# A graph-network cell on one core: half of the embedding blocks loaded transposed, adjacency blocks loaded singly, four direct groups for six

## The chip, the cores and the metric

The kernel runs on one core of one Trainium2 chip. The metric is the device time of one execution in microseconds (us), the median of several. The core has five engines with queues of their own (TensorE or PE, VectorE or DVE, ScalarE or ACT, GpSimd or POOL, SyncE or SP) and 16 DMA engines that they share.

## The reference

One step of a gated graph cell on 2048 graphs of 50 nodes, hidden size 128, float32. Each node's state is a row of an embedding table with 12,501 rows.

```python
hidden = emb[items]                                              # (2048, 50, 128)
input_in  = A[:, :, :50] @ (hidden @ w_in.T + b_in) + b_iah
input_out = A[:, :, 50:] @ (hidden @ w_out.T + b_out) + b_oah
gi = concat([input_in, input_out]) @ w_ih.T + b_ih
gh = hidden @ w_hh.T + b_hh
r, z = sigmoid(gi_r + gh_r), sigmoid(gi_z + gh_z)
new = tanh(gi_n + r * gh_n)
out = new + z * (hidden - new)
```

## The kernel before

The work has two stages. All linear maps of `hidden` depend on the vocabulary row alone, so the **table stage** computes them once per row and stores in HBM a table with rows of 768 floats: 128 for `in`, 128 for `out`, 384 for `gh`, and 128 of the embedding itself. The **group stage** then takes 5 graphs (250 nodes, two halves of 125) at a time, 410 groups, gathers their table rows, and does the aggregation with the adjacency, the gates and the blend.

The table stage goes through 49 tiles of 256 embedding rows. SP loads a tile into one of 6 slots of `emb_rows` (`load_emb`); PE transposes it into a PSUM bank (`transpose_emb`, one entry ahead); ACT rounds it into `emb_high`; DVE subtracts the low part into `emb_low` (`split_emb`); PE multiplies with the weights in three terms (`linear`, 12 matmuls); DVE adds the bias into the slot of `rows` (`rows_of`, two instructions); ACT copies the embedding beside it and issues the store of 768 KB two tiles later (`store_rows`). ACT and DVE wait for the store of the tile that had the slot last, so a tile cannot overtake the store 6 tiles behind it.

Among the tiles stand `DIRECT` (6) **direct entries**: groups 0 to 5, whose embedding rows are gathered straight from `emb` by POOL (two gathers for each group) and whose table rows are computed in place, not stored. They have a place at entry 13 and every 7th entry after it. So there are 55 entries. After all stores of the table have landed, POOL issues the gathers from the table for group 6, 7 and so on, and PE has groups 0 to 5 to work on meanwhile.

In the group stage PE's order is: aggregate groups 0 and 1, mark the banks, gates of group 0, then for each group aggregate the one two ahead and do its own gates. So the aggregation of group 4 comes after the gates of groups 0 and 1, that of group 6 after the gates of 0 to 3.

Each engine runs its own program in the order of the code, with semaphores between them. DMAs are issued from SP's, ACT's and POOL's queues. SP's order in the table stage is: the loads of the tiles, and behind the load of tile 20 (`ADJ_AT`) the 18 loads of the first nine groups' adjacency in one piece. PE begins with `sum_const`, four matmuls on the gate weights `w_all`, loaded by SP; their result goes into the bias.

Of the kernel before, what the change touches and what calls it, by code (L numbers as in the profile page):

```python
# [30 lines left out]
TABLE_SLOTS = 6  # L31
# [3 lines left out]
ADJ_AT = 20  # L35
BANK = 512
DIRECT, DIRECT_AT, DIRECT_STEP = 6, 13, 7
# [44 lines left out]

def entry_of(t):
    return next(i for i in range(t, ENTRIES) if direct_at(i) is None and tile_at(i) == t)
# [6 lines left out]
def build(nc, adjacency, items, emb, identity, w_tab, w_ih, b_tab, b_ih, b_agg, out):  # L91
# [3 lines left out]
    with ExitStack() as ctx:  # L95
# [6 lines left out]
        def sem(name):  # L102
            return ctx.enter_context(nc.semaphore(name))
# [25 lines left out]
        emb_rows = sbuf("emb_rows", [128, TABLE_SLOTS, 2, HIDDEN])  # L129
        emb_high = sbuf("emb_high", [HIDDEN, 2, TABLE_TILE], f32r)  # L130
# [35 lines left out]
        emb_split = sem("emb_split")  # L166
        state_copied = sem("state_copied")
# [31 lines left out]

        def agg_view(s):  # L200
            at = (s % AGG_BANKS) * BANK
            return agg_ps[:, at:at + 2 * GROUP].rearrange("p (m c) -> p m c", m=4)
# [4 lines left out]
        def _(sp):  # L207
            def load_emb(t):
                s, r = t % TABLE_SLOTS, t // TABLE_SLOTS
                if r > 0:  # L210
                    sp.wait_ge(state_copied, t - TABLE_SLOTS + 1)
                    sp.wait_ge(emb_transposed, entry_of(t - TABLE_SLOTS) + 1)
                sp.dma_start(emb_rows[:, s, :, :], emb_v[t]).then_inc(emb_loaded[s], 16)  # L213

            def load_adj(r, s):
                slot = (s // TRIO) % ADJ_SLOTS
                for half in range(2):
                    at = 0
                    for b, (low, high) in enumerate(SPANS[half]):
                        sp.dma_start(adj[low:high, slot, half, b, :],  # L220
                                     adjacency[r * (BODY // TRIO) + s // TRIO, half, at:at + high - low])\
                            .then_inc(adj_loaded[slot], 16)
                        at += high - low
# [31 lines left out]
        def _(pool):  # L255
            pool.iota(lane[:, :], [[0, 1]], base=0, channel_multiplier=1).then_inc(lane_ready, 1)
# [9 lines left out]
            pool.wait_ge(index_ready, 1)  # L266
            load_index(0, 0)
            pool.wait_ge(near_index_ready, 1)
            pool.sem_inc(gathers_begun, 1)
            for g in range(DIRECT):  # L270
# [30 lines left out]
        def _(pe):  # L301
# [9 lines left out]
            def transpose_emb(i):  # L311
# [5 lines left out]
                if i >= 2:  # L317
                    pe.wait_ge(emb_split, i - 1)
                at = (i % 2) * BANK
# [5 lines left out]
            def linear(i):  # L325
                pe.wait_ge(emb_split, i + 1)
# [17 lines left out]
            transpose_emb(1)  # L344
# [72 lines left out]
        def _(act):  # L417
            act.dma_start(w_tab_sb[:, :], w_tab).then_inc(tab_weights_loaded, 16)
            act.dma_start(bias_tab[:, :], b_tab.partition_broadcast(128)).then_inc(biases_loaded, 16)
            act.dma_start(bias_ih[:, :], b_ih.partition_broadcast(128)).then_inc(biases_loaded, 16)  # L420
# [10 lines left out]
            for i in range(ENTRIES):  # L431
                at = (i % 2) * BANK
                act.wait_ge(emb_transposed, i + 1)
                if i >= 2:
                    act.wait_ge(linear_done, 2 * (i - 1))
                nc.scalar.activation(emb_high[:, i % 2, :], agg_ps[:, at:at + TABLE_TILE], ACT.Copy)\  # L436
                    .then_inc(emb_high_ready, 1)
                if direct_at(i) is None:
                    t = tile_at(i)
                    s = t % TABLE_SLOTS  # L440
                    if t >= TABLE_SLOTS:
                        act.wait_ge(row_stored[s], 16 * (t // TABLE_SLOTS))
                    nc.scalar.activation(rows[:, DIRECT + s, :, H_AT:ROW], emb_rows[:, s, :, :], ACT.Copy)\
# [3 lines left out]
                    if t == ADJ_AT:  # L447
# [59 lines left out]
        def _(dve):  # L507
# [10 lines left out]
            def split_emb(i):  # L518
                at = (i % 2) * BANK
                dve.wait_ge(emb_high_ready, i + 1)  # L520
                nc.vector.tensor_tensor(emb_low[:, i % 2, :], agg_ps[:, at:at + TABLE_TILE],
# [11 lines left out]
            split_emb(1)  # L533
# [19 lines left out]
            for i in range(ENTRIES):  # L553
                t = tile_at(i)
                if i == ADJ_AT + 6:
                    split_weights()
# [3 lines left out]
                if i + 2 < ENTRIES:  # L560
                    split_emb(i + 2)
# [119 lines left out]
```

## Time and profile before

| | |
|---|---|
| median of 3 runs | 1425.79 us (1425.74 to 1427.54) |
| the profiled execution's own time | 1425.66 us |
| its span | 1423.8 us |
| PE busy | 1397.7 us, 98% of the span |
| DVE, ACT, POOL busy | 79%, 71%, 60% |
| moved by DMA | 472.16 MB, mean 332 GB/s |

The profile is of one execution. Its time is 1.9 us above its span, and 0.1 us under the median, so a change of the span is read as a change of the median. Busy time says which engine has work, not which one sets the end. "PEclk" is the granted clock of TensorE as a share of full speed, and "DMA share" the mean busy share of the 16 DMA engines.

### The profile page before, as it was taken

How to read it: one execution, taken by the hardware profiler on the slowest of the kernel's cores; microseconds unless marked ns; L12 is line 12 of the kernel's file. 1: busy time of each engine (PE TensorE's matmuls, PEld its weight loads, DVE VectorE, ACT ScalarE, POOL GpSimd, SP SyncE). 2: the span in 40 equal slices, each digit the busy share in tenths (PEclk: the TensorE clock that was granted, in tenths of full speed). 3: DMA queues.
4: the chain of work that ended last, by engine and by line, in shares of the span. 5: the costliest groups of instructions: out<-in, count | busy, mean ns of one | idle time of the engine just before them, and what ended most of it. 6: DMA issues, size and time to landing. Idle time of an engine off the chain costs nothing.

```text
span 1423.8 us, 29678 instructions
## 1 busy us (share of the span) xinstructions
PE 1397.7 (98%) x8980; PEld 1394.4 (98%) x8980; DVE 1125.7 (79%) x2022; ACT 1010.7 (71%) x2159; POOL 847.8 (60%) x863
## 2 busy tenths in 40 slices
PE   7799999999999999999999999999999999999998
PEld 6799999999999999999999999999999999999998
DVE  6698777877877787787787777778778777777877
ACT  2233877777777777777777777777777777777776
POOL 4000766666666666666666666666666666666660
PEclk9899999999999999999999999999999999999999
DMA  7998999999999999999999999999999999999993
GB/s 286 364 379 353 335 376 340 337 337 337 336 332 334 335 332 343 330 332 338 338 333 337 333 329 337 340 333 331 339 334 333 332 336 328 337 343 330 336 339 110
DMA packets 166758, 472.16 MB, mean 332 GB/s; under 512 B 31360, under 2 KB 81984, under 8 KB 166720
## 3 DMA queue, kind: packets, MB, share of 16 engines
q0 software_dynamic: 65104, 319.00, 65.2%
q1 hardware_dynamic: 94128, 113.30, 24.7%
q10 hardware_dynamic: 7488, 39.39, 6.9%
q8 instruction: 20, 0.33, 0.1%
q14 instruction: 18, 0.15, 0.0%
HBM read 379.29 MB, written 92.27 MB: 331 GB/s over the span
## 4 chain that ended last, share of the span: by engine, by line
PE 97%; SPq 2%; DMA 1%; DVE 1%; ACT 0%; issue 0%; ACTq 0%
PE gate_ps L394 60%; PE agg_ps L377 29%; PE gate_ps L336 6%; SPq L220 1%; PE agg_ps L322 1%; DMA w_all<-w_ih 0%; PE gate_ps L307 0%; DMA emb_rows<-emb 0%; DVE rows L542 0%; DVE diff L606 0%; DVE result L612 0%; DVE clamped L571 0%; PE gate_ps L360 0%; DVE new L587 0%; SPq L213 0%
## 5 line engine op out<-in xcount | busy, mean ns | idle before, releaser
L293 POOL DMA_INDIRECT rows<-table,near_index x808 | 822.2, 1018 | 502.5 <-issue 213.7
L394 PE MATMUL gate_ps<-w_high,x_high 128*125 128x384 f32 x1640 | 593.6, 362 | 1.1 <-ACT gate_ps L465 1.1
L394 PE MATMUL gate_ps<-w_high,x_low 128*125 128x384 f32 x1640 | 554.8, 338 | 0.0
L394 PE MATMUL gate_ps<-w_low,x_high 128*125 128x384 f32 x1640 | 551.0, 336 | 0.0
L377 PE MATMUL agg_ps<-adj,rows 125*128 125x150 f32 x3280 | 485.4, 290 | 0.0
L377 PEld LDWEIGHTS agg_ps<-adj,rows 125*128 125x128 f32 x3280 | 463.5, 189 | 0.0
L457 ACT ACTIVATE x_high<-agg_ps 128x500 fp32r<-128x500 f32 x410 | 244.2, 596 | 163.7 <-PE agg_ps L377 162.8
L475 ACT ACTIVATE rz<-gate_ps 125x512 f32<-125x512 f32 x410 | 244.9, 597 | 144.3 <-PE gate_ps L394 143.0
L587 DVE TENSOR_TENSOR new<-rz,rows 125x256 f32<-125x256 f32 x410 | 174.6, 426 | 193.6 <-ACT rz L475 183.4
L579 DVE TENSOR_TENSOR x_low<-agg_ps,x_high 128x500 fp32r<-128x500 f32 x410 | 278.9, 680 | 46.7 <-ACT x_high L457 6.0
L394 PEld LDWEIGHTS gate_ps<-w_high,x_high 128*125 128x125 f32 x1640 | 304.9, 186 | 1.4 <-DVE x_low L579 1.4
L394 PEld LDWEIGHTS gate_ps<-w_low,x_high 128*125 128x125 f32 x1640 | 305.1, 186 | 0.0
L394 PEld LDWEIGHTS gate_ps<-w_high,x_low 128*125 128x125 f32 x1640 | 302.7, 185 | 0.0
L463 ACT ACTIVATE gate_ps<-rows 125x512 f32<-125x512 f32 x410 | 239.6, 584 | 0.5 <-PE gate_ps L360 0.5
L591 DVE TENSOR_TENSOR new<-gate_ps,new 125x256 f32<-125x256 f32 x410 | 173.9, 424 | 14.1
L480 ACT ACTIVATE new<-new 125x256 f32<-125x256 f32 x410 | 171.7, 419 | 8.0 <-DVE new L591 6.5
L612 DVE TENSOR_TENSOR result<-diff,new 125x512 f32<-125x512 f32 x205 | 145.1, 708 | 17.9 <-DMA out<-result 0.9
L465 ACT ACTIVATE gate_ps<-bias_gate 125x256 f32<-125x256 f32 x410 | 151.3, 369 | 0.0
L599 DVE TENSOR_TENSOR diff<-rows,new 125x512 f32<-125x512 f32 x205 | 139.7, 682 | 1.0 <-ACT new L480 1.0
L606 DVE TENSOR_TENSOR diff<-diff,rz 125x512 f32<-125x512 f32 x205 | 140.3, 685 | 0.0
L542 DVE TENSOR_TENSOR rows<-gate_ps,bias_tab 128x640 f32<-128x640 f32 x110 | 89.5, 823 | 3.1 <-PE gate_ps L336 1.8
L436 ACT ACTIVATE emb_high<-agg_ps 128x256 fp32r<-128x256 f32 x55 | 21.3, 387 | 88.6 <-PE agg_ps L322 88.6
(40 smaller groups left out, 461.5 us busy)
## 6 DMA issues: line engine op xcount, KB each, us to landing
out<-result SPq DMA_DIRECT2D x205, 256.0 KB
adj<-adjacency SPq DMA_DIRECT2D x548, 75.0 KB
table<-rows ACTq DMA_DIRECT2D x49, 768.0 KB, 5.1
rows<-table,near_index POOLq DMA_INDIRECT x808, 6.0
adj<-adjacency SPq DMA_DIRECT2D x274, 37.5 KB
emb_rows<-emb SPq DMA_DIRECT2D x49, 128.0 KB, 4.7
item<-items POOLq DMA_DIRECT2D x1, 432.0 KB, 5.7
w_all<-w_ih SPq DMA_DIRECT2D x1, 384.0 KB, 6.9
```

What stands on the lines that cost most here:

```text
L293: pool.indirect_dma_start(out=rows[:, slot, q, :], out_offset=None, in_=table, in_offset=bass.IndirectOffsetOnAxis(ap=near_index[:, part, ...
L377: last = nc.tensor.matmul(agg_ps[:, at:at + 3 * NODES], rows[0:HALF, slot, q, n * HIDDEN:(n + 1) * HIDDEN], adj[0:HALF, adj_slot, q, :, co ...
L394: last = nc.tensor.matmul(pair[0:HALF, q * BANK:q * BANK + GATES * HIDDEN], x[:, x_slot, 2 * n + q, 0:HALF], w[:, n, :], start=False, stop ...
L457: nc.scalar.activation(x_high[:, s % X_SLOTS, :, 0:HALF], agg_view(s), ACT.Copy)\
L463: nc.scalar.activation(halves(pair, 0, 2 * HIDDEN), rows[0:HALF, s % ROW_SLOTS, :, GH_RZ:GH_N], ACT.Copy)
L465: nc.scalar.activation(halves(pair, 2 * HIDDEN, 3 * HIDDEN), bias_gate[0:HALF, None, 2 * HIDDEN:3 * HIDDEN].to_broadcast([HALF, 2, HIDDEN] ...
L475: nc.scalar.activation(rz[0:HALF, s % TAIL_SLOTS, :, :], halves(gate_ps[s % PAIRS], 0, 2 * HIDDEN), ACT.Sigmoid).then_inc(rz_ready, 1)
L480: nc.scalar.activation(new[0:HALF, s % TAIL_SLOTS, :, :], new[0:HALF, s % TAIL_SLOTS, :, :], ACT.Tanh)\
L579: nc.vector.tensor_tensor(x_low[:, s % X_SLOTS, :, 0:HALF], agg_view(s), x_high[:, s % X_SLOTS, :, 0:HALF].bitcast(f32), ALU.subtract)\
L587: nc.vector.tensor_tensor(new[0:HALF, at, :, :], rz[0:HALF, at, :, 0:HIDDEN], rows[0:HALF, s % ROW_SLOTS, :, GH_N:H_AT], ALU.mult)\
L591: nc.vector.tensor_tensor(new[0:HALF, at, :, :], halves(gate_ps[s % PAIRS], 2 * HIDDEN, 3 * HIDDEN), new[0:HALF, at, :, :], ALU.add).then_ ...
L612: nc.vector.tensor_tensor(result[0:HALF, at:at + 2, :, :], diff[0:HALF, at:at + 2, :, :], new[0:HALF, at:at + 2, :, :], ALU.add).then_inc( ...
```

## The change

- Every odd tile is loaded twice: in rows as before, for the copy of the embedding into the table, and from `emb_t`, a transposed copy of these tiles made on the host, into one of 4 slots of a new buffer `emb_cols`. PE no longer transposes odd tiles; ACT rounds them from `emb_cols`, and POOL, not DVE, subtracts the low part (`split_cols`). Even tiles and direct entries go as before.
- `TABLE_SLOTS` goes from 6 to 8 and `DIRECT` from 6 to 4; there are 53 entries.
- The 18 adjacency loads go singly, one behind each of the tile loads 10 to 27.
- `w_all` moves from SP's queue to ACT's, behind `w_tab`; the two bias loads move from ACT's queue to the head of POOL's.
- POOL's program of the table stage is now a loop over the entries. It holds the subtractions of the odd tiles and, at entry 5, the wait for the indices and the gathers of the direct groups.

```diff
-TABLE_SLOTS = 6
+TABLE_SLOTS = 8
-ADJ_AT = 20
+SPLIT_AT = 20
+COL_SLOTS = 4
+ADJ_FROM = 10
-DIRECT, DIRECT_AT, DIRECT_STEP = 6, 13, 7
+DIRECT, DIRECT_AT, DIRECT_STEP = 4, 13, 7
+def by_dma(i):
+    return direct_at(i) is None and tile_at(i) % 2 == 1
...
@@ sync: load_emb(t)
-                    sp.wait_ge(emb_transposed, entry_of(t - TABLE_SLOTS) + 1)
+                    sp.wait_ge(emb_transposed, transposed_to(entry_of(t - TABLE_SLOTS)))
+                if t % 2 == 1:
+                    k = t // 2
+                    if k >= COL_SLOTS:
+                        sp.wait_ge(cols_split, k - COL_SLOTS + 1)
+                    sp.dma_start(emb_cols[:, k % COL_SLOTS, :], emb_t[k]).then_inc(cols_loaded[k % COL_SLOTS], 16)
...
-            sp.dma_start(w_all[:, :, :], w_ih.rearrange("n k c -> k n c")).then_inc(gate_weights_loaded, 16)
             for t in range(1, TABLE_TILES):
                 load_emb(t)
-                if t == ADJ_AT:
+                if t == ADJ_FROM:
                     sp.wait_ge(zeroed, 2)
-                    for s in range(0, ADJ_SLOTS * TRIO, TRIO):
-                        load_adj(0, s)
+                k = t - ADJ_FROM
+                if 0 <= k < 6 * ADJ_SLOTS:
+                    load_block(0, k // 6 * TRIO, k % 6 // 3, k % 3)
...
@@ gpsimd
+            pool.dma_start(bias_ih[:, :], b_ih.partition_broadcast(128)).then_inc(biases_loaded, 16)
+            pool.dma_start(bias_tab[:, :], b_tab.partition_broadcast(128)).then_inc(biases_loaded, 16)
...
+            def split_cols(i):
+                pool.wait_ge(emb_high_ready, i + 1)
+                pool.tensor_tensor(emb_low[:, i % 2, :], cols_of(i), emb_high[:, i % 2, :].bitcast(f32),
+                                   ALU.subtract).then_inc(cols_split, 1)
...
+            for i in range(ENTRIES):
+                if by_dma(i):
+                    if i >= 2:
+                        pool.wait_ge(linear_done, 2 * (i - 1))
+                    split_cols(i)
+                if i == 5:
+                    pool.wait_ge(index_ready, 1)
+                    load_index(0, 0)
+                    pool.wait_ge(near_index_ready, 1)
+                    pool.sem_inc(gathers_begun, 1)
+                    for g in range(DIRECT):
+                        gather_direct(g)
...
@@ tensor
             def linear(i):
-                pe.wait_ge(emb_split, i + 1)
+                if by_dma(i):
+                    pe.wait_ge(cols_split, loaded_to(i))
+                else:
+                    pe.wait_ge(emb_split, transposed_to(i))
...
-                if i + 1 < ENTRIES:
+                if i + 1 < ENTRIES and not by_dma(i + 1):
                     transpose_emb(i + 1)
                 linear(i)
...
@@ scalar
+            act.dma_start(w_all[:, :, :], w_ih.rearrange("n k c -> k n c")).then_inc(gate_weights_loaded, 16)
...
-                nc.scalar.activation(emb_high[:, i % 2, :], agg_ps[:, at:at + TABLE_TILE], ACT.Copy)\
-                    .then_inc(emb_high_ready, 1)
+                nc.scalar.activation(emb_high[:, i % 2, :], cols_of(i), ACT.Copy).then_inc(emb_high_ready, 1)
...
@@ vector
-                if i + 2 < ENTRIES:
+                if i + 2 < ENTRIES and not by_dma(i + 2):
                     split_emb(i + 2)
```

Two places show how rows move. The first is POOL's program of the table stage. `rows<-emb,near_index` is a gather for a direct group, `rows<-table,near_index` one from the finished table, `emb_low<-emb_cols,emb_high` the new subtraction. Before:

```order
L256 IOTA lane 128x1
L257 MEMSET adj 128x5400
L258 MEMSET result 128x1024
L259 DMA item<-items 128x864
L262 COPY near_index<-index 128x24 [waits index_ready]
L272 DMA rows<-emb,near_index 128x128 [waits near_index_ready]
L272 DMA rows<-emb,near_index 128x128 x11
L293 DMA rows<-table,near_index 128x768 [waits row_stored4,row_stored3,row_stored5,row_stored2,row_stored0,row_stored1]
```

And of the change:

```order
L292 DMA item<-items 128x864
L301 TENSOR_TENSOR emb_low<-emb_cols,emb_high 128x256 [waits emb_high_ready]
L301 TENSOR_TENSOR emb_low<-emb_cols,emb_high 128x256 [waits emb_high_ready,linear_done] x2
L295 COPY near_index<-index 128x24 [waits index_ready]
L306 DMA rows<-emb,near_index 128x128 [waits near_index_ready]
L306 DMA rows<-emb,near_index 128x128 x7
L301 TENSOR_TENSOR emb_low<-emb_cols,emb_high 128x256 [waits emb_high_ready,linear_done] x21
L340 DMA rows<-table,near_index 128x768 [waits row_stored5,row_stored4,row_stored6,row_stored3,row_stored7,row_stored2,row_stored0,row_stored1]
```

The eight gathers now stand between the subtractions of tiles 5 and 7; before, nothing on POOL was needed by the tiles. The second place is SP's queue around the first adjacency loads. Before:

```order
L213 DMA emb_rows<-emb 128x256 [waits emb_transposed,state_copied] x15
L220 DMA adj<-adjacency 64x300 [waits zeroed]
L220 DMA adj<-adjacency 64x300
L220 DMA adj<-adjacency 32x300 x2
L220 DMA adj<-adjacency 64x300 x4
L220 DMA adj<-adjacency 32x300 x2
L220 DMA adj<-adjacency 64x300 x4
L220 DMA adj<-adjacency 32x300 x2
L220 DMA adj<-adjacency 64x300 x2
L213 DMA emb_rows<-emb 128x256 [waits emb_transposed,state_copied] x28
```

And of the change, from the load of tile 9 on:

```order
L240 DMA emb_cols<-emb_t 128x256 [waits cols_split,emb_transposed,state_copied]
L241 DMA emb_rows<-emb 128x256
L241 DMA emb_rows<-emb 128x256 [waits emb_transposed,state_copied]
L247 DMA adj<-adjacency 64x300 [waits zeroed]
L240 DMA emb_cols<-emb_t 128x256 [waits cols_split,emb_transposed,state_copied]
L241 DMA emb_rows<-emb 128x256
L247 DMA adj<-adjacency 64x300
L241 DMA emb_rows<-emb 128x256 [waits emb_transposed,state_copied]
L247 DMA adj<-adjacency 32x300
```

Between two tile loads there is now one adjacency load instead of a block of 18, and each odd tile has a second load, which waits for POOL's subtraction four odd tiles back.

## Rows read from the trace of the kernel before

**Rows 1.** Chain that ended last, by line, share of the span.

```profile
PE gate_ps L394 60%; PE agg_ps L377 29%; PE gate_ps L336 6%; SPq L220 1%; PE agg_ps L322 1%; DMA w_all<-w_ih 0%; PE gate_ps L307 0%; DMA emb_rows<-emb 0%; DVE rows L542 0%; DVE diff L606 0%; DVE result L612 0%; DVE clamped L571 0%; PE gate_ps L360 0%; DVE new L587 0%; SPq L213 0%
```

**Rows 2.** Table of windows over the table stage; columns stand in its first line.

```profile
core 0: us, PE busy (x) PEld busy (x) DVE busy (x) ACT busy (x) POOL busy (x), PEclk, DMA share, GB/s
0.00:2.30 2.30, 0.00 (x0) 0.00 (x0) 0.17 (x1) 0.13 (x1) 1.65 (x6) 1.00 0.20 7
2.30:12.00 9.70, 3.63 (x8) 1.92 (x9) 1.64 (x4) 2.58 (x4) 4.78 (x3) 1.00 0.87 274
12.00:16.00 4.00, 4.00 (x27) 4.00 (x27) 3.77 (x7) 1.38 (x4) 0.00 (x0) 1.00 0.11 33
...
32.00:56.00 24.00, 24.00 (x171) 23.91 (x170) 23.71 (x37) 7.96 (x23) 6.07 (x7) 1.00 1.03 412
...
60.00:72.00 12.00, 5.59 (x25) 5.55 (x26) 2.67 (x5) 1.38 (x4) 0.00 (x0) 0.57 0.73 241
...
88.00:122.00 34.00, 34.00 (x242) 33.88 (x241) 33.65 (x52) 10.83 (x31) 0.00 (x0) 1.00 1.01 402
...
0.00:138.30 138.30, 118.85 (x797) 115.82 (x797) 113.84 (x179) 41.53 (x113) 18.02 (x21) 0.96 0.92 353
```

**Rows 3.** Groups by line, 0 to 140 us: count, busy us, mean ns.

```profile
L542 DVE TENSOR_TENSOR rows<-gate_ps,bias_tab 128x640 f32<-128x640 f32 x110 | 89.5, 823 | 3.1 <-PE gate_ps L336 1.8
...
L521 DVE TENSOR_TENSOR emb_low<-agg_ps,emb_high 128x256 fp32r<-128x256 f32 x55 | 22.8, 414 | 9.1 <-ACT emb_high L436 9.0
```

**Rows 4.** Timeline of PE late in the table stage: start, length, what.

```profile
124.20 0.38 PE L322 MATMUL agg_ps<-ident,emb_rows 128*128 128x128 f32 x2
...
126.19 0.38 PE L322 MATMUL agg_ps<-ident,emb_rows 128*128 128x128 f32 x2
```

**Rows 5.** DMA queues in 88 to 122 us: packets, MB, share.

```profile
q10 hardware_dynamic: 2148, 11.74, 84.8%
q1 hardware_dynamic: 2063, 1.87, 16.0%
```

**Rows 6.** DMA issues, 0 to 140 us: count, KB each, us to landing.

```profile
w_all<-w_ih SPq DMA_DIRECT2D x1, 384.0 KB, 6.9
...
bias_tab<-b_tab ACTq DMA_DIRECT2D x1, 320.0 KB, 4.5
```

**Rows 7.** Issue to landing of the table's stores, 38 to 44, 132 to 136 us.

```profile
DMA to landing us min/median/max: 8.3/8.4/8.5
...
DMA to landing us min/median/max: 3.2/3.3/3.4
```

**Rows 8.** Timeline of the start: first matmuls on `w_all`, rows of entry 3.

```profile
9.05 2.93 PE L307 MATMUL gate_ps<-w_all,spread 128*128 128x384 f32 x4 [3.48 <-DMA w_all<-w_ih]
...
19.54 1.70 DVE L542 TENSOR_TENSOR rows<-gate_ps,bias_tab 128x640 f32<-128x640 f32 x2
```

**Rows 9.** Timeline of POOL: direct gathers and the first gather from the table.

```profile
25.14 1.02 POOL L272 DMA_INDIRECT rows<-emb,near_index  x1 [0.91 <-POOL near_index L262]
26.47 0.94 POOL L272 DMA_INDIRECT rows<-emb,near_index  x1 [0.31 <-issue]
...
139.14 0.94 POOL L293 DMA_INDIRECT rows<-table,near_index  x1 [99.24 <-DMA table<-rows]
```

**Rows 10.** Timeline of PE behind its wait that ends at 66 us.

```profile
66.41 0.69 PE L322 MATMUL agg_ps<-ident,emb_rows 128*128 128x128 f32 x2 [8.72 <-DMA emb_rows<-emb]
...
66.75 0.61 PE L336 MATMUL gate_ps<-w_tab_high,emb_high 128*128 128x320 f32 x1
...
70.10 0.63 PE L322 MATMUL agg_ps<-ident,emb_rows 128*128 128x128 f32 x2
```

**Rows 11.** Timeline of PE at the start of the group stage.

```profile
133.90 2.20 PE L377 MATMUL agg_ps<-adj,rows 125*128 125x150 f32 x16
...
144.56 1.18 PE L377 MATMUL agg_ps<-adj,rows 125*128 125x150 f32 x8
```

**Rows 12.** DMA issues of the page, whole execution: gathers from the table, landing us.

```profile
rows<-table,near_index POOLq DMA_INDIRECT x808, 6.0
```

More of the change, by code:

```diff
@@ L80, in tile_at, with transposed_to, loaded_to @@
     return i - directs_before(i)
+def by_dma(i):
+    return direct_at(i) is None and tile_at(i) % 2 == 1
+def transposed_to(i):
+    return sum(not by_dma(k) for k in range(i + 1))
+def loaded_to(i):
+    return sum(by_dma(k) for k in range(i + 1))
 def entry_of(t):
@@ L88, in exists, with build @@
     return not isinstance(r, int) or r * BODY + s < GROUPS
-def build(nc, adjacency, items, emb, identity, w_tab, w_ih, b_tab, b_ih, b_agg, out):
+def build(nc, adjacency, items, emb, emb_t, identity, w_tab, w_ih, b_tab, b_ih, b_agg, out):
     f32, f32r, i32 = mybir.dt.float32, mybir.dt.float32r, mybir.dt.int32
@@ L166, in build @@
         emb_split = sem("emb_split")
+        cols_split = sem("cols_split")
+        cols_loaded = [sem(f"cols_loaded{s}") for s in range(COL_SLOTS)]
         state_copied = sem("state_copied")
@@ L198, in halves, with cols_of @@
             return pair[0:HALF, :].rearrange("p (q c) -> p q c", q=2)[:, :, low:high]
+        def cols_of(i):
+            if by_dma(i):
+                return emb_cols[:, tile_at(i) // 2 % COL_SLOTS, :]
+            at = ((transposed_to(i) - 1) % 2) * BANK
+            return agg_ps[:, at:at + TABLE_TILE]
         def agg_view(s):
@@ L211, in load_emb, with load_block @@
                     sp.wait_ge(state_copied, t - TABLE_SLOTS + 1)
-                    sp.wait_ge(emb_transposed, entry_of(t - TABLE_SLOTS) + 1)
-                sp.dma_start(emb_rows[:, s, :, :], emb_v[t]).then_inc(emb_loaded[s], 16)
+                    sp.wait_ge(emb_transposed, transposed_to(entry_of(t - TABLE_SLOTS)))
[4 more added lines that the diff above has]
+                    sp.dma_start(emb_cols[:, k % COL_SLOTS, :], emb_t[k]).then_inc(cols_loaded[k % COL_SLOTS], 16)
+                sp.dma_start(emb_rows[:, s, :, :], emb_v[t]).then_inc(emb_loaded[s], 16)
+            def load_block(r, s, half, b):
+                slot = (s // TRIO) % ADJ_SLOTS
+                low, high = SPANS[half][b]
+                at = sum(last - first for first, last in SPANS[half][:b])
+                sp.dma_start(adj[low:high, slot, half, b, :],
+                             adjacency[r * (BODY // TRIO) + s // TRIO, half, at:at + high - low])\
+                    .then_inc(adj_loaded[slot], 16)
             def load_adj(r, s):
-                slot = (s // TRIO) % ADJ_SLOTS
                 for half in range(2):
[L218 to L223, printed above, removed]
+                    for b in range(3):
+                        load_block(r, s, half, b)
             load_emb(0)
@@ L264, in load_index, with gather_direct @@
                     .then_inc(near_index_ready, 1)
[L266 to L270, printed above, removed]
+            def split_cols(i):
+                pool.wait_ge(emb_high_ready, i + 1)
+                pool.tensor_tensor(emb_low[:, i % 2, :], cols_of(i), emb_high[:, i % 2, :].bitcast(f32),
+                                   ALU.subtract).then_inc(cols_split, 1)
+            def gather_direct(g):
                 for q in range(2):
@@ L316, in transpose_emb @@
                     pe.wait_ge(rows_loaded[g], 32)
-                if i >= 2:
-                    pe.wait_ge(emb_split, i - 1)
-                at = (i % 2) * BANK
+                k = transposed_to(i)
+                if k > 2:
+                    pe.wait_ge(emb_split, k - 2)
+                at = ((k - 1) % 2) * BANK
                 for n in range(2):
@@ L663 @@
         "emb": emb,
+        "emb_t": emb.reshape(TABLE_TILES, 128, 2, HIDDEN)[1::2].transpose(0, 3, 2, 1).reshape(
+            TABLE_TILES // 2, HIDDEN, TABLE_TILE),
         "identity": np.eye(128, dtype=np.float32),
```

21 lines of the change are left out of this document (11 added, 10 removed).

## The prediction

> **What bounds the kernel now.** I read the chain that ended last first. PE's two group-stage lines hold 60% and 29% of it and the table's matmuls 6% [rows 1]: the group stage is PE from end to end, and the change leaves its instructions alone. So the question is when PE gets into it, which the windows of the first 138.3 us tell [rows 2]. At full clock an entry takes PE 1.99 us (126.19 less 124.20 [rows 4]) and DVE 2 x 0.823 + 0.414 = 2.06 us, slightly overlapped [rows 3]; both are full in the windows 32 to 56 and 88 to 122. But there the DMA share is 1.03 and 1.01 too, with 412 and 402 GB/s. This third column matters most. A share near 1 could be packets that merely take longer side by side, so I looked at the stores' landing: 3.3 us where nothing competes, 8.4 us in 38 to 44 [rows 7], which is a queue. A store takes 84.8% x 34 us / 11.74 MB x 0.786 MB = 1.93 us of all 16 engines, a tile load 16.0% x 34 / 1.87 x 0.131 = 0.38 us [rows 5]. Six tiles in seven entries are 6 x 2.31 / 1.03 = 13.5 us of DMA against 7 x 1.99 = 13.9 us of PE: the table stage is held by PE, DVE and DMA at once, with 0.4 us between them.
>
> Two holes stand out: 60 to 72 us, where PE waited 8.72 us for a tile queued behind 18 adjacency loads [rows 10] and the DMA share fell to 0.73, and 12 to 16 us, where the share is 0.11 because the six first tiles are in and no store is ready.
>
> **The end of the table stage.** The last store is issued at 135.0 and lands 3.3 us later, at 138.3 [rows 7]; POOL's first gather from the table starts at 139.14 [rows 9]. A group needs two, 1.25 us apart as the direct ones [rows 9], and one lands in 6.0 us [rows 12]: the first gathered group is there 0.84 + 1.25 + 6.0 = 8.1 us after the last store. PE begins aggregating at 133.90 and reaches the aggregation of group 4 at 144.56 [rows 11], 10.7 us later. Two groups at 3.13 us stand before group 6 (1424 us less 145 over 408 groups gives the same), so it comes at about 150.8, and its rows at 146.4: 4.4 us to spare. With four direct groups, the one that needs the table is group 4: PE wants it at 144.56 on the old clock, and it comes 8.1 us after the last store.
>
> **What the change does to PE and DVE.** Without its transposes an odd entry takes 12 matmuls; they took 70.10 less 66.75 = 3.35 us at half clock [rows 10], so 1.7 us at full, and the average entry 1.86 us. DVE loses every other subtraction: 1.85 us. Two entries go. All this would end the table's matmuls some 10 us sooner, if DMA followed.
>
> **What it does to DMA.** 24 more loads are 24 x 0.38 = 9.1 us; the least is the same at share 1.03, 8.9, the most by the window 60 to 72 (0.73 x 12 us / 2.9 MB, which is 3.0 us per MB) 9.5. Two direct groups fewer are 0.26 MB, at a load's price 0.7 us less. In 138.3 us the share was 0.92, so 127.2 us of work [rows 2]; it becomes 135.6, and at 1.03 takes 131.7 us. An odd tile and an even one now cost 2 x 1.93 + 3 x 0.38 = 5.0 us of share, 4.85 of time, against 3.7 of PE: DMA alone is the bound, and the eight slots let PE run ahead until it waits for stores.
>
> Not covered by work: the start (share 0.20 in 2.3 us: 1.8 us lost), the landing behind the last transfer (3.3 less 1.93: 1.4 us), and a new hole. The old holes fill: twelve loads instead of six stand at the start, and adjacency goes singly.
>
> **The new hole.** POOL's gathers come between the subtractions of tiles 5 and 7, and PE needs the second. Before, DVE finished entry 3's rows at 21.24 [rows 8], POOL had copied the indices at 24.2 (25.14 less the 0.91 us that the first gather waited), and issued a gather every 1.25 us (0.94 and 0.31 between them) from 25.14 on [rows 9]; the eighth would end at 25.14 + 7 x 1.25 + 0.95 = 34.9, 10.7 us after the copy. Now all is earlier: `w_all` on ACT's queue stands where `bias_tab` stood, which landed in 4.5 us against 6.9 [rows 6], so it is in at 6 to 7 instead of 9.05 [rows 8], 2.4 us gained, and two entries lack transposes (0.5 us). The copy ends at about 21.2, the last gather at 31.9. The subtraction itself is not in the trace; DVE's took 0.414 us and POOL's gather 0.95, I take 0.7. It shows in PE only above about 1.5 us (an entry less ACT's rounding), so later ones cost nothing. So entry 7 starts at about 32.5. PE is through entry 6 at about 25 (DVE owes it entry 4's rows and a subtraction, 2.06 us behind the indices, then 12 matmuls): it waits some 7.4 us. A wait of 8.72 before left half clock (1.2 for 2.4 GHz), so entry 7 takes 3.4 us, and with DVE's rows store 7 goes out at about 37. Till PE stopped, DMA got: the old first 16 us (0.46 + 8.4 + 0.4 = 9.3 us), six more loads (2.3), seven stores (13.5), ten loads (3.8), some adjacency (1.2), eight gathers (1.4): 31.5, which at 1.03 keeps it busy to 32.9. SP's queue stands too, at the transposed load of tile 15, which waits for that subtraction with the loads of 15 and 16 behind it; with those, four loads freed at 32.5 add 1.5. Then it is idle until store 7 moves at 38: about 4 us. The bounds are 0 (backlog covers it) and 7.4 (none). The biases at the head of POOL's queue push its memsets by a microsecond or two, and the first to need these is the adjacency load behind tile 10.
>
> **The sum.** Last store at 131.7 + 1.8 + 1.4 + 4 = 138.9 us, against 138.3: what the filled holes give, the loads and the new hole take. Rows of group 4 at 138.9 + 8.1 = 147.0, 2.4 us later than PE came to it before. PE is there long before that: with six stores still out (6 x 2.4 us) its last matmul is some 13 us ahead of the last store, it comes to group 4 at 136 to 137 and waits 10 us. Before, PE resumed at 66.41 at half clock, and 12 matmuls took 3.35 us [rows 10]; the 0.57 in 60 to 72 is 0.43 x 12 / 0.5 = 10.3 us at half, so it lasted to 70.3 at least [rows 2]. Some 4.2 us at half lose 2.1 us; the bounds are 0, if the clock holds, and twice that. So 1425.66 + 2.4 + 2.1 = **1430 us**, 0.3% over the median (the profiled execution is within 0.2 us of it). Differences under 0.2% (2.9 us) I call the same, about what runs of this kernel can tell.
>
> **Rivals.**
> - *DMA is not a bound* (faster). The shares are stretched, and the engines follow PE. The table's matmuls end at about 121 (resumed at 32.5, two entries partly at half clock, 44 at 1.88), the last store lands 4.4 us later as before, group 4 is there at 133.9, 10.7 us early: 1415. For: PE never waited for stores up to 56 us. Against: 49 stores, 61 loads and the adjacency, some 49 MB between 13 and 125.7 us less the hole, would need 450 GB/s, and landing rose to 8.4 us at 412.
> - *A deeper queue moves more* (same, or just faster). 402 GB/s stood with a short queue, 412 with a long one [rows 2]; eight slots make it longer, and another 10 to 20 GB/s take 131.7 x 10/422 to 20/432 = 3 to 6 us off: 1424 to 1427. Against: 32 to 56 us was a full queue already. The Trainium skill (DMA: Bandwidth & Descriptors, section Bandwidth) speaks for it: it gives 435 GB/s as the ceiling of the 16 engines, and by that the time would be about 1423, an estimate from the page; no row here reaches it.
> - *The two holes cancel* (same). The backlog covers POOL's gathers, or the clock holds while PE waits for group 4: 1430 less 2 to 4, so 1426 to 1428.
> - *Short packets cost more than bytes say* (slower). A load is 128 rows of 1 KB, and three in five tile DMAs are now loads, where it was one in two. If one costs 0.6 us in that mix, 73 x 0.22 = 16 us of work come on top, less the 4 us of the hole at best: 1442 to 1446. Against: 0.38 was measured in the mix. It decides from about 0.5 us.
>
> **How the numbers follow.** My case 0.50, own range 1425.5 to 1435; the holes cancel 0.20; a deeper queue 0.10; no bound 0.12; short packets 0.08. Of my case a fifth falls within 0.2%, of the deeper queue two fifths beyond it: slower 0.40 + 0.08 = 0.48, same 0.10 + 0.20 + 0.06 = 0.36, faster 0.12 + 0.04 = 0.16. The range goes from 1418, which leaves out most of the case without a bound, to 1438.
>
> **What would show it.** Right: PE idle some 7 us near 25 to 32 with POOL's gathers running; DMA share 1.02 or more from 42 to 135; stores landing in 10 us and more; PE waiting about 10 us for gathered rows of group 4, half clock behind. Wrong: shares under 0.95 with PE full (the first rival), last store before 135, or PE at half clock inside the table stage past 40 us.

## The result and the profile after

| | before | after |
|---|---|---|
| median | 1425.76 us (1425.11 to 1427.54, 6 runs) | 1431.62 us (1430.68 to 1432.74, 6 runs) |
| profiled execution, its span | 1425.66 us, 1423.8 us | 1430.68 us, 1428.9 us |
| ratio of the times | | 1.0038, 95% interval 1.0026 to 1.0050 |

The change made the kernel 0.4% slower. The spans differ by 5.1 us, the medians by 5.9. The first view is the same as in [rows 1], the chain that ended last, by line, of the page of the kernel after.

```profile
PE gate_ps L444 60%; PE agg_ps L427 29%; PE gate_ps L387 5%; DMA emb_rows<-emb 2%; DMA table<-rows 1%; POOL rows L306 1%; DMA bias_agg<-b_agg 0%; PE agg_ps L370 0%; DVE rows L592 0%; DMA rows<-table,near_index 0%; PE gate_ps L354 0%; DVE diff L656 0%; DVE result L662 0%; DVE spread L564 0%; DVE clamped L621 0%
```

PE's group-stage lines hold the same 60% and 29%. The table stage's matmuls fell from 6% to 5%, and in their place stand things that are not PE: 2% of two tile loads, 1% of a store, 1% of POOL's gathers. So again the question is when PE gets into the group stage, and the windows answer it; the columns are those of [rows 2].

```profile
core 0: us, PE busy (x) PEld busy (x) DVE busy (x) ACT busy (x) POOL busy (x), PEclk, DMA share, GB/s
...
12.00:16.00 4.00, 4.00 (x30) 4.00 (x29) 3.79 (x7) 1.20 (x4) 0.00 (x0) 1.00 0.60 213
...
32.00:42.00 10.00, 7.37 (x37) 7.37 (x38) 4.00 (x6) 1.42 (x4) 2.99 (x4) 0.66 0.64 217
...
56.00:72.00 16.00, 16.00 (x114) 15.96 (x113) 15.43 (x23) 6.57 (x19) 2.94 (x4) 1.00 1.03 412
72.00:88.00 16.00, 11.88 (x70) 11.34 (x70) 10.38 (x16) 3.32 (x9) 1.47 (x2) 0.86 1.04 411
88.00:122.00 34.00, 34.00 (x230) 33.84 (x229) 31.47 (x44) 12.34 (x35) 5.91 (x9) 0.97 0.99 388
122.00:136.00 14.00, 12.78 (x87) 12.22 (x86) 10.47 (x15) 5.16 (x13) 1.44 (x2) 1.00 1.02 422
```

Read the last three columns. The hole at 12 to 16 us, 0.11 before, has a share of 0.60, and 56 to 72 us, where 60 to 72 had 0.73, stands at 1.03. A new hole is there, 0.64 in 32 to 42 us: 3.6 of 10 us lost. From 56 us on the DMA engines are nearly as full as in the best windows of before, and at no more than the same 412 GB/s until 122 us, when few loads are left. They finish no sooner because there is more to move. The next two views are timelines (start, length, what, and in brackets the idle time ahead and what ended it), POOL's first.

```profile
22.93 0.20 POOL L295 COPY near_index<-index 128x24 int32<-128x24 int32 x1 [2.41 <-DVE index L624]
24.03 1.02 POOL L306 DMA_INDIRECT rows<-emb,near_index  x1 [0.90 <-POOL near_index L295]
...
32.88 0.94 POOL L306 DMA_INDIRECT rows<-emb,near_index  x1 [0.30 <-issue]
33.84 0.73 POOL L301 TENSOR_TENSOR emb_low<-emb_cols,emb_high 128x256 fp32r<-128x256 f32 x1
...
141.82 0.95 POOL L340 DMA_INDIRECT rows<-table,near_index  x1 [15.37 <-DMA table<-rows]
```

Eight gathers of 0.95 us with 0.30 between them stand from 24.03 to 33.82, and only then the subtraction of tile 7, which takes 0.73 us. The first gather from the table starts at 141.82, against 139.14 in [rows 9]. And PE, at the four places that matter:

```profile
8.56 2.90 PE L354 MATMUL gate_ps<-w_all,spread 128*128 128x384 f32 x4 [3.20 <-DVE spread L564]
...
34.63 0.64 PE L387 MATMUL gate_ps<-w_tab_high,emb_high 128*128 128x320 f32 x1 [6.42 <-POOL emb_low L301]
...
84.46 0.69 PE L370 MATMUL agg_ps<-ident,emb_rows 128*128 128x128 f32 x2 [4.07 <-DMA emb_rows<-emb]
...
147.65 2.37 PE L427 MATMUL agg_ps<-adj,rows 125*128 125x150 f32 x8 [6.08 <-DMA rows<-table,near_index]
...
152.78 1.19 PE L427 MATMUL agg_ps<-adj,rows 125*128 125x150 f32 x8
```

PE is held 6.42 us by POOL's subtraction (28.2 to 34.63), 4.07 us by a tile load (80.4 to 84.46), and 6.08 us by the rows of group 4. It comes to the aggregation of group 4 at 147.65 less 6.08, which is 141.57, and starts it at 147.65; [rows 11] had 144.56 with no wait. That is 3.1 us. Then group 4 takes 152.78 less 147.65 = 5.13 us instead of the 3.13 of a group at full clock, since PE runs at half clock after its wait (the granted clock is 0.50 of full speed, 1.2 GHz for 2.4, from 147.65 to 151.7): 2.0 us more. 3.1 + 2.0 is the 5.1 us of the span. The chain of waits, piece by piece (start, length, what), says what the rows waited for:

```profile
71.50 12.91 DMA emb_rows<-emb
...
113.57 13.34 DMA emb_rows<-emb
...
131.81 9.19 DMA table<-rows
...
143.08 4.53 DMA rows<-table,near_index
147.65 2.37 PE agg_ps L427 x8
```

The last store is issued at 131.81 and lands 9.19 us later, at 141.0; before it was issued at 135.0 and landed in 3.3 [rows 7]. PE, DVE and ACT are through with the table 3 us sooner, and the store stands in a queue for all of that and 2.7 us more. (Its issue hangs on a second late load, the one of 113.57, for which PE's weight load waited 0.40 us.)

### The profile page after: what moved, and what is told of

It reads as the page before. It is cut to its first block, busy times and chain, and to the rows that moved or that the text cites. A ratio compares the mean times of both kernels' runs of the same rounds, so it can differ in the third digit from the quotient of the medians.

```text
span 1428.9 us, 29575 instructions
## 1 busy us (share of the span) xinstructions
PE 1394.9 (98%) x8904; PEld 1390.4 (97%) x8904; DVE 1117.0 (78%) x1992; ACT 1010.4 (71%) x2157; POOL 866.0 (61%) x889
## 4 chain that ended last, share of the span: by engine, by line
PE 94%; DMA 3%; DVE 1%; POOL 1%; issue 0%; ACT 0%; SPq 0%; POOLq 0%; DVEq 0%; ACTq 0%
PE gate_ps L444 60%; PE agg_ps L427 29%; PE gate_ps L387 5%; DMA emb_rows<-emb 2%; DMA table<-rows 1%; POOL rows L306 1%; DMA bias_agg<-b_agg 0%; PE agg_ps L370 0%; DVE rows L592 0%; DMA rows<-table,near_index 0%; PE gate_ps L354 0%; DVE diff L656 0%; DVE result L662 0%; DVE spread L564 0%; DVE clamped L621 0%
## 5 line engine op out<-in xcount | busy, mean ns | idle before, releaser
L592 DVE TENSOR_TENSOR rows<-gate_ps,bias_tab 128x640 f32<-128x640 f32 x106 | 86.4, 824 | 15.4 <-PE gate_ps L387 12.2
L387 PE MATMUL gate_ps<-w_tab_high,emb_high 128*128 128x320 f32 x212 | 71.5, 337 | 8.1 <-POOL emb_low L301 6.4
```

## The experiments

The theory on which all of them are weighed: the bytes that DMA has to move, with the holes in which it moves none, set the last store; that sets the rows of the first gathered group; and POOL's gathers in one piece make a hole. Rival A: the engines set it (the chain PE, ACT, POOL, DVE), and the loads are hidden. Rival B: the two direct groups that are gone are the whole loss. Differences below are each kernel's median less the median of the kernel before in the same batch (1425.76 to 1426.50).

**One: the gathers spread.** The change, with the gathers of one direct group behind each of the subtractions of tiles 5, 7, 9 and 11.

```diff
-                    for g in range(DIRECT):
-                        gather_direct(g)
+                if i >= 5 and i % 2 == 1 and (i - 5) // 2 < DIRECT:
+                    gather_direct((i - 5) // 2)
```

> The change, with the gathers of one direct group behind each of the subtractions of tiles 5, 7, 9 and 11, in place of all eight behind tile 5. Theory (the last store sets the end, and the stores are held up by DMA): PE's wait of 6.4 us for the subtraction of tile 7 and the DMA hole at 32 to 42 us go, the last store lands some 4 us earlier (137 for 141), PE still waits for group 4 with half clock behind: 1427 to 1428. Rival A (the chain through PE and POOL sets the end, DMA only follows): the whole 6.4 us and the half clock behind them come back: 1423 or less. Rival B (the loss is two direct groups fewer, the hold is hidden): 1431 to 1432.

1426.37 us, +0.3, ratio 1.0002 (0.9993 to 1.0011): 5.6 us better than the change, and 0.6 us under the theory's range. Its window 32 to 42, and PE's waits (what is waited for, us in total, times, longest):

```profile
32.00:42.00 10.00, 10.00 (x72) 9.97 (x71) 9.70 (x15) 3.52 (x11) 5.01 (x6) 1.00 1.03 409
```

```profile
PE agg_ps L370 <- DMA emb_rows<-emb: 10.9, 5, 3.9
PE agg_ps L427 <- DMA rows<-table,near_index: 3.8, 1, 3.8
...
PE gate_ps L387 <- POOL emb_low L301: 0.2, 1, 0.2
```

The hole is gone (share 1.03, PE full), and PE's wait for POOL is 0.2 us. In its place PE waits 10.9 us in five pieces for tile loads, and DMA stays full meanwhile. The first gather from the table comes at 138.34, 3.5 us sooner than in the change, and that in an execution of 1429.64 us, 3.3 over the median. The hold of POOL's queue was thus worth nearly the whole loss, and without it the change is a draw, not a gain. As a name for the whole loss rival B falls here already: four direct groups stay, and the loss is gone.

**Two: no transposed loads.** The change without them; all tiles go through PE and DVE as before, eight slots and four direct groups stay.

```diff
 def by_dma(i):
-    return direct_at(i) is None and tile_at(i) % 2 == 1
+    return False
...
-                if t % 2 == 1:
+                if False:
...
```

> The change without transposed loads: PE transposes every tile, DVE subtracts every low part; eight slots, four direct groups, single adjacency loads and the moved queues stay. Theory: 9.1 us less DMA work and no hold on POOL; the table stage falls back to 1.99 us for an entry, 53 entries, last store at 126 to 128, the rows of group 4 at 133 to 135: 1415 to 1418. Rival A (engines set the pace): PE and DVE have more to do per entry, 1.99 for 1.87, so 53 entries cost 6 us more, less the 6.4 us of the hold: 1429 to 1432. Rival B (four direct groups are what costs): 1429 or more.

1421.43 us, -4.65, ratio 0.9967 (0.9955 to 0.9980). Faster than before, so the theory has the side right, but the time is 3 us over its range. The first gather came only at 131.48, and PE was ahead of it:

```profile
PE agg_ps L428 <- DMA rows<-table,near_index: 4.9, 1, 4.9
```

With four direct groups PE waits 4.9 us for the rows of group 4 even here.

**Three: only the adjacency singly.** The kernel before, with its 18 adjacency loads one behind each tile load from tile 10 on, and nothing else of the change.

```diff
...
-                if t == ADJ_AT:
+                if t == ADJ_FROM:
                     sp.wait_ge(zeroed, 2)
-                    for s in range(0, ADJ_SLOTS * TRIO, TRIO):
-                        load_adj(0, s)
+                k = t - ADJ_FROM
+                if 0 <= k < 6 * ADJ_SLOTS:
+                    load_block(0, k // 6 * TRIO, k % 6 // 3, k % 3)
```

> The kernel before, with one edit of the change: one adjacency load behind each tile load from 10 to 27 in place of 18 behind tile 20. Theory: PE's wait of 8.72 us and the DMA hole at 60 to 72 go; DMA work of 127 us at 1.03 and the holes at the start and the end put the last store at 130 to 132 for 138.3: 1416 to 1419. Rival A (engines): 8.7 us and 2 us of half clock come back, 1415. Rival C (the adjacency's own bytes are what PE waited for, wherever they stand): 1425.

1418.33 us, -7.75, ratio 0.9951 (0.9938 to 0.9965), as expected. Window 56 to 72:

```profile
56.00:72.00 16.00, 14.25 (x99) 13.44 (x97) 13.76 (x23) 5.21 (x15) 0.00 (x0) 1.00 1.04 413
```

The hole of [rows 2] is closed (1.04 for 0.73) and the clock stays full; the first gather from the table comes at 133.21, 5.9 us sooner than in [rows 9]. This part of the change was worth 7.75 us, and the rest of it cost 13.6.

**Four: the transposed loads doubled.** Each is issued a second time into a buffer that nothing reads, so 24 loads of 128 KB come on top and no engine but SP, which issues them, has more to do.

```diff
...
+                        sp.wait_ge(spare_loaded[k % COL_SLOTS], 16 * (k // COL_SLOTS))
+                    sp.dma_start(spare[:, k % COL_SLOTS, :], emb_t[k]).then_inc(spare_loaded[k % COL_SLOTS], 16)
```

> The change, with each transposed load issued twice, the second into a buffer that nobody reads. Theory (DMA bound): 24 x 0.38 us more work at 1.03, less what falls into the hole at 32 to 42 us: the last store 6 to 9 us later, 1437 to 1441. Rivals A and B (engines, or direct groups): 1431 to 1433.

1438.63 us, +12.6, ratio 1.0082 (1.0068 to 1.0096), as the theory expected; rival A falls. From its timeline, POOL's first gather from the table, and PE's first two aggregations behind it:

```profile
150.62 0.95 POOL L344 DMA_INDIRECT rows<-table,near_index  x1 [15.67 <-DMA table<-rows]
...
157.48 1.29 PE L431 MATMUL agg_ps<-adj,rows 125*128 125x150 f32 x8 [1.39 <-DMA rows<-table,near_index]
...
160.69 1.26 PE L431 MATMUL agg_ps<-adj,rows 125*128 125x150 f32 x8
```

The gather is 8.8 us later than in the change: 0.37 us for each of 24 loads, and 0.38 us of share at 1.03 is 0.37. (The first gather of one program moves by a microsecond between executions, 141.82 in the change and 142.93 in the sixth experiment below, which is 0.05 us a load.) So a load of 1 KB packets costs the 0.38 us that the kernel before showed, and not 0.6. By the byte it is dearer than a store all the same: 0.38 us for 0.131 MB is 2.9 us per MB, 1.93 us for 0.786 MB is 2.5. Group 4 starts 9.8 us later, but PE came later too and waited 1.4 us for 6.1; behind that wait the group takes 3.2 us for 5.1, without half clock (1.00 granted). 9.8 less 1.9 is the 7.9 us between the two spans (1436.8 and 1428.9).

**Five: six direct groups and six slots in the change.** For rival B.

```diff
-TABLE_SLOTS = 8
+TABLE_SLOTS = 6
...
-DIRECT, DIRECT_AT, DIRECT_STEP = 4, 13, 7
+DIRECT, DIRECT_AT, DIRECT_STEP = 6, 13, 7
```

> The change with six direct groups and six table slots as before; the gathers stay in one piece, so POOL issues twelve behind tile 5. Theory: PE is held some 11 us at entry 7 (five more for four gathers) and the last store lands 2 to 4 us later than in the change, but group 6 is what needs the table, 6.3 us of PE's work later, and PE does not wait for it: 1427 to 1430, no half clock at the start of the group stage. Rival B (the loss is two direct groups fewer): 1426 or less.

1435.39 us, +8.9, ratio 1.0057 (1.0044 to 1.0071): slower than the change, where rival B had 1426 or less, and my own number is missed by 5 us. I had not carried POOL's twelve gathers through. By itself this does not clear the direct groups, since the edit lengthens the hold of POOL's queue as well; the first experiment does, and the table below prices them together with the slots. Windows, and PE's wait:

```profile
32.00:42.00 10.00, 0.98 (x4) 0.98 (x5) 0.00 (x0) 0.00 (x0) 7.12 (x8) 0.50 0.51 183
42.00:56.00 14.00, 14.00 (x91) 13.97 (x90) 11.66 (x17) 4.05 (x11) 2.20 (x3) 0.90 0.70 271
```

```profile
PE gate_ps L387 <- POOL emb_low L301: 12.6, 1, 12.6
```

Four gathers more hold PE 12.6 us instead of 6.4; they are 4 x 1.25 = 5.0 of the 6.2 us. The DMA share is 0.51 and then 0.70: 9.1 us of hole against 3.6. The gather from the table comes at 150.00, and PE does not wait for its rows. So the hold grows with the number of gathers.

**Six: matmuls ahead of group 4.** Thirty matmuls on the gate weights, into the bank that the aggregation then overwrites, to keep PE busy in its wait, and so the clock up.

```diff
...
+                if is_first(r) and s == DIRECT:
+                    pe.wait_ge(split_done, g - AGG_BANKS + 1)
+                    for _ in range(WARM):
+                        nc.tensor.matmul(agg_ps[:, ...], w_high[:, 0, 0:128], w_high[:, 0, :], start=True, stop=True)
```

> The change, with 30 matmuls of 384 columns on gate weights, into the PSUM bank that group 4 is about to write, ahead of PE's wait for that group's rows (30 x 0.176 = 5.3 us in a wait of 6.1). Theory: PE stays at 2.4 GHz and the 2.0 us that the half clock took from 147.65 to 151.67 come back: 1429.5. If the clock costs nothing, because something else sets the pace there: 1431 to 1432.

1432.14 us, +5.6, ratio 1.0042 (1.0028 to 1.0056): just above the range of its second case, in which the clock costs nothing. PE's timeline tells why this says little:

```profile
145.90 5.39 PE L421 MATMUL agg_ps<-w_high 128*128 128x384 f32 x30
151.13 1.19 PE L433 MATMUL agg_ps<-adj,rows 125*128 125x150 f32 x8
...
154.24 1.19 PE L433 MATMUL agg_ps<-adj,rows 125*128 125x150 f32 x8
```

Group 4 took 154.24 less 151.13 = 3.11 us, so the 2.0 us of half clock did come back. But in this execution PE came to group 4 only at 145.90, 4.3 us later than in the change's profile (tile loads held it 8.0 us in three pieces), and the matmuls stood until 151.13, with no wait for rows behind them: the start was 3.5 us later than the change's 147.65. 3.5 less 2.0 is the 1.5 us between the spans, nearly (1430.3 and 1428.9). For the time it settles nothing.

**Seven and eight: both again with six slots and six direct groups.** Seven is the second experiment with the edit of the fifth, eight the first with it.

> Without transposed loads, and with six direct groups and six slots: of the change, the single adjacency loads and the moved queues alone are left. Theory: the last store at about 131, group 6 needed long behind its rows, PE full from the table stage on, so PE's 55 entries and waits decide: 1416 to 1418.5, a little under the kernel before with single adjacency (1418.3), because the matmuls on the gate weights start 0.5 us earlier. Rival B: the same as with four direct groups, 1421.4, if these cost nothing.

> The change with its gathers spread and with six direct groups and six slots; of its parts only the transposed loads are left against the kernel above. Theory: the last store as with spread gathers, 137, group 6 not waited for, PE's matmuls of the table at most four stores ahead of the last: 1420 to 1422.5. Rival A (engines): less work for PE and DVE in every second entry, so below the kernel without transposed loads: 1412 to 1415. Rival B: 1426.

Seven: 1419.27 us, -7.2, ratio 0.9947 (0.9934 to 0.9961), 0.8 us above its range. Its difference to the third experiment that costs anything is where the biases and `w_all` are issued, and each ratio lies in the other's interval. Eight: 1425.43 us, -1.1, ratio 0.9991 (0.9982 to 1.0000), 3 us above its range. Its waits:

```profile
PE agg_ps L370 <- DMA emb_rows<-emb: 11.7, 5, 3.6
```

No wait for gathered rows is left, but the tile loads hold PE 11.7 us as in the first experiment, so with six groups as cover PE itself arrives late. Between seven and eight stand the transposed loads with their subtractions on POOL: 6.2 us of time, 6.6 us in the first gather (133.12 and 139.69).

**Nine: more load slots in the change.** `emb_rows` with 14 slots for 8 and `emb_cols` with 7 for 4, so that loads are issued longer ahead.

```diff
+EMB_SLOTS = 14
-COL_SLOTS = 4
+COL_SLOTS = 7
...
-                s, r = t % TABLE_SLOTS, t // TABLE_SLOTS
+                s, r = t % EMB_SLOTS, t // EMB_SLOTS
...
```

> The change, with 14 slots for tile loads in rows and 7 for transposed ones, in place of 8 and 4: loads can be issued six tiles earlier. In the change PE waits 4.07 us for a tile's load at 80 us and runs at half clock behind it. Theory (DMA's total work sets the end): that wait goes, but the last store lands within 1.5 us of the change, because only what was idle at 92 to 100 us comes back; the end of the table shifts from PE's wait for tiles to stores or to group 4: 1430 to 1432. Rival A (PE's waits add to the end): the 4 us and the 2.8 us of half clock come back, 1425 to 1427.

1428.49 us, +2.7, ratio 1.0019 (1.0010 to 1.0028), between the two ranges.

```profile
PE gate_ps L388 <- POOL emb_low L302: 7.7, 1, 7.7
PE agg_ps L371 <- DMA emb_rows<-emb: 4.3, 2, 2.7
PE agg_ps L428 <- DMA rows<-table,near_index: 3.9, 1, 3.9
```

POOL's hold stays (7.7 us here); the wait near 80 us is gone, and the first gather comes at 139.28 for 141.82. So 3.1 us of the loss go with tile loads that landed late. DMA stood idle less: its share is 0.72 in 32 to 42 us and 1.03 in 88 to 122, for 0.64 and 0.99 in the change, which is 2.2 us in all.

**Ten and eleven: twelve load slots in the third experiment's kernel.** Ten gives `emb_rows` 12 slots there. Eleven is ten with six instructions more on SP, ahead of the group stage:

```diff
+PAD = 6
...
             for t in range(1, TABLE_TILES):
+                if 20 <= t < 20 + PAD:
+                    sp.sem_inc(padded, 1)
                 load_emb(t)
```

> The kernel before with single adjacency loads, the fastest so far, and 12 slots for tile loads in place of 6. There PE waits 0.97, 0.88 and 0.66 us for tile loads, and PE's last matmul of the table, not the rows of group 6, is what starts the group stage. Theory: these 2.5 us come back as far as DMA lets stores keep up: 1416 to 1418. If DMA's work holds this kernel too: 1418 to 1419.5.

Ten: 1445.32 us, +19.5, ratio 1.0139 (1.0122 to 1.0155), far from both. The table stage did become what was hoped for (no wait of PE for loads, first gather at 131.41). (Of the 2.5 us of waits that the expectation counts for loads, 0.88 was a wait for DVE.) The loss is in the group stage. PE's waits from 300 to 1400 us:

```profile
PE agg_ps L383 <- DMA adj<-adjacency: 16.4, 9, 3.5
```

Nine waits for adjacency, about 2 us each; the kernel lost more than these 16.4 us, as most leave half clock behind (the granted clock is 0.991 over the whole execution, 0.999 in the third experiment). The first three stand 115 and 118 us apart, the length of 36 groups (112.7 us at 3.13) and a wait: the loop over the group stage has a body of 36 groups. The chain of waits in 355 to 382 us goes back from one of them:

```profile
361.86 0.05 SPq L61
361.92 4.62 issue
366.54 0.06 SPq L61
...
366.79 2.27 issue
369.06 0.56 SPq L221
...
372.44 5.15 DMA adj<-adjacency
```

At its loop's turn (L61) SP does nothing that the profile shows for 4.62 and then 2.27 us; the adjacency loads behind go out 7 us late. The queues of the page (packets, MB, share) name a candidate:

```profile
q14 instruction: 63, 0.52, 0.1%
```

63 packets of instructions, where before, after and the third experiment have 18: 45 more, five for each of the loop's nine turns. Twelve slots need six wait instructions less on SP (29672 instructions in all for 29678), which moves the loop's place; hence the eleventh.

> Twelve load slots with single adjacency again, and six instructions more on SP ahead of the group stage's loop, which put that loop where it stood with eight fewer... that is, where it stood in the kernel with single adjacency alone. Theory A (SP fetches its instructions again at each of the loop's nine turns, because of where the loop stands: 63 packets on the instruction queue q14 against 18): q14 back at 18 packets, no waits for adjacency, and the better table stage counts: first gather from the table near 131.4 us, time 1415.5 to 1417.5 us. Rival B (the slots themselves, their place in SBUF or what they change of the loads, bring the waits): nine waits for adjacency again, 1442 to 1448 us.

Eleven: 1415.26 us, -10.9, ratio 0.9924 (0.9911 to 0.9938), the fastest of all.

```profile
q14 instruction: 18, 0.15, 0.0%
```

18 packets again, no wait for adjacency, first gather at 131.08. Six instructions that do nothing are worth 30 us. So the waits came from where SP's loop stands and not from the slots, which are good for 3.2 us. That SP fetches its instructions anew at each turn is how the 45 packets are read; no run shows it apart from them.

**Twelve: the change with spread gathers and 14 and 7 slots**, the edits of the first and the ninth together.

> The change with its direct gathers spread and with 14 and 7 load slots. Theory A (both holes of the engines closed: late tile loads still cost the spread version 2 to 3 us): PE's waits for tile loads fall from 10.9 us to under 5, first gather from the table at 136 to 137.5, 1423 to 1425 us. Rival B (DMA's shares were full already, its work alone sets the last store): first gather at 138 or later, 1425.5 to 1427 us.

1424.54 us, -1.6, ratio 0.9992 (0.9983 to 1.0001): the time is in theory A's range, and the first gather (135.09) ahead of it. But tile loads still held PE 9.2 us in this profile (an execution 1.9 us above the median), not under 5, so that part of A is missed.

The medians, in a row from before to after, split the change. Each step depends on what stands before it, and the second is smaller than the intervals of its two kernels:

| step | kernels compared | us |
|---|---|---|
| adjacency singly | three less before | -7.75 |
| biases and `w_all` on other queues | seven less three | +0.52 |
| eight slots, four direct groups | two less seven | +2.58 |
| transposed loads, subtractions on POOL | one less two | +4.94 |
| the gathers in one piece in POOL's loop | after less one | +5.57 |
| together | | +5.86 |

## Why the prediction was right

1430 was forecast, 1431.62 came, by the likeliest case and its mechanism.

- **The bound.** Right: DMA's bytes set the last store. The fourth experiment prices them at 0.37 us a load, and the second and seventh show that taking the loads out pays, though PE and DVE then have their work back.
- **DMA's sum.** The work was right: DMA's share of the first 141.0 us is 0.96, which is 135.4 us for 135.6 forecast. The last store was put at 138.9 and landed at 141.0, so 2.1 us more than forecast went unused. The hole at POOL's gathers was sized right (4 us forecast, 3.6 measured), though the backlog's end there, 32.9, counts the first 2.3 us as wholly lost; by its own terms it is 32.4. Two other losses were put at nothing. "The old holes fill" was half true: 12 to 16 us stayed at a share of 0.60, which at 1.03 is 1.7 us. And no step had PE's wait for the tile load of 71.50: 4.07 us, then half clock, and behind it eight microseconds with a share of 0.90, another 1.0 us. (The end was 0.5 us better than put down: 136 to 141 us have a share of 0.84, which is 0.9 us for 1.4.) The columns are those of [rows 2]:

```profile
84.00:92.00 8.00, 7.54 (x35) 7.54 (x36) 3.85 (x6) 2.10 (x6) 0.73 (x1) 0.61 1.03 396
92.00:100.00 8.00, 8.00 (x57) 7.98 (x56) 7.71 (x12) 2.58 (x7) 1.35 (x2) 1.00 0.90 337
```

  I had let PE wait for stores only, and in the table stage no engine but POOL waited for one. The ninth experiment, without the wait near 80 us, has the gather 2.5 us sooner.
- **The new hole's beginning.** The hold was to be 7.4 us, from 25 to 32.5, and was 6.4, from 28.2 to 34.6 (7.6 in the sixth experiment's profile, whose program is the same up to there). It ended 2 us later, because the start gained 0.5 of the 2.4 us. `w_all` did land in 4.2 us, but `sum_const` began at 8.56 instead of 6 to 7 (9.05 before), for it needs DVE's `spread` too, and that waits for `bias_agg`:

```profile
7.12 1.30 DVE L564 TENSOR_SCALAR spread<-ones,bias_agg 128x128 f32<-128x128 f32 x2 [6.10 <-DMA bias_agg<-b_agg]
```

  A wait behind the one that is removed: [rows 8] showed only the one that came last. POOL's subtraction, taken as 0.7, is 0.73.
- **From the last store to PE.** 8.1 us were forecast and 6.6 measured (147.65 less 141.0): the second gather of group 4 landed in 4.5 us where the median of [rows 12] is 6.0. This is 1.5 us too long. It nearly cancels the 2.1 us of the last store, and that is luck: the aggregation itself is 0.65 us off, 147.0 and 147.65.
- **PE's wait and the half clock.** PE came at 141.57, not 136 to 137, and waited 6.1 us, not 10. Its last matmul of the table was 10 us ahead of the last store and not 13: no store held it up, but the tile loads did. The half clock cost 2.0 us against 2.1. The sum is +3.1 + 2.0 for +2.4 + 2.1, and the median 0.9 us above the profiled execution is the rest.
- **The rivals.** *DMA not a bound* falls by the second and fourth experiments. *A deeper queue* was not seen: 412 GB/s in 56 to 72 us, as before, and at most 417 in such a window with the ninth experiment's slots; the highest was 422, in 122 to 136, when few loads were left. The Trainium skill (DMA: Bandwidth & Descriptors, section Bandwidth) gives 435 GB/s as the ceiling of the fabric at the 16 ports into SBUF. No window shown here reached it. *The two holes cancel* falls with the profile after, where both stand. *Short packets* falls by the fourth: 0.37 us a load, not 0.6.
- **What would show it.** The hole, the idle PE and the half clock came as said. Stores did not take 10 us and more to land (9.1 to 9.6 for the last six), and the share was 0.99, not 1.02, in 88 to 122 us. One sign that was named for a wrong prediction did come, half clock past 40 us; it belongs to the tile loads, not to another bound.

The size of the gain that was given away was not in the prediction: it counted the single adjacency among "the old holes fill", and by itself that edit is worth 7.75 us.

## What to carry to other kernels

Where the DMA share stands at 1, an edit that buys engine time with bytes can lose, as the transposed loads did here (4.9 us): price both in one unit before making it, and make the edits that only reorder transfers by themselves first. A batch of slow issues must not stand in the program of an engine on which a pipeline depends at every step; spread it over the steps. When a small edit costs far more than it touches, compare the instruction queues' packets on the two pages before looking for a cause in the data.

## What the runs showed of the hardware that was not expected

- Tile loads can land far later than stores in the same full queues. In the change's 68 to 76 us they took 12.2 us (the stores issued in 66 to 78: 7.6), though a load is a sixth of a store; in 88 to 122 us the medians are 6.2 and 6.7. SP's own issue of a load got slow as well: 0.34 us for the first in the hole, 1.25 in the full stretch. In the kernel before it was 0.33 in 93 to 118 us, with DMA about as full (1.01).

```profile
34.66 0.34 SPq L240 DMA_DIRECT2D emb_cols<-emb_t  x1
...
67.83 1.25 SPq L240 DMA_DIRECT2D emb_cols<-emb_t  x1
```

  No experiment took this apart; that loads stand behind the stores' packets is a reading of these rows, not shown.
- Where a loop stands in an engine's instructions can cost its queue 7 us at each turn (tenth and eleventh experiments), with nothing busy in the profile and 45 packets on one instruction queue as the sign. Which places are bad was not tried.
- One kernel's executions differ in how the loads queue: PE came to group 4 at 141.57 in the change's profile and at 145.90 in the sixth experiment's, whose program is the same up to there, and the medians of the two kernels are 0.5 us apart.
